# Layer norm inside a fused mixer and expert kernel: per-token mean and deviation spread once a block by TensorE, instead of one shift product a chunk

## The chip, the cores and the metric

The kernel runs on one core of one Trainium2 chip. The metric is the device time of one execution in microseconds (us), and for a version the median of its runs. The kernel before has 2463.25 us, the median of 3 runs (2460.27 to 2468.15).

## The reference, cut to what matters

The input x has 4 sequences of 1024 tokens, 1024 wide, in float32. After a layer norm, two branches are added to x: a gated recurrent mixer and a mixture of 64 experts. The change touches the mixer's second layer norm only.

```python
q = (x @ Wq).reshape(B, S, H, Dh); v = (x @ Wv).reshape(B, S, H, Dh)
# states: states[t] = sigmoid(beta) * states[t-1] + v[t], by head
y = (q * states).reshape(B, S, D)
mu = jnp.mean(y, axis=-1, keepdims=True); var = jnp.var(y, axis=-1, keepdims=True)
y = (y - mu) * jax.lax.rsqrt(var + LN_EPS) * ln_g + ln_b
y = y * jax.nn.silu(x @ Wg)
return y @ Wo
# experts: top 8 of 64 a token, silu(x@w1.T) * (x@v1.T) @ w2, added by weight
```

## The kernel before, in words

The program is written by hand, one instruction list for each engine, tied together by semaphores. Tokens go in 8 blocks j of 512, and channels in 8 chunks m of 128. In the mixer y is held turned, channels on the partitions and tokens along the row (`yb`, eight tiles of 128x512). Every float32 product is made of three: each operand is split into a high part (`_hi`, a rounding copy on ScalarE) and the rest (`_lo`, a subtraction on VectorE, sometimes on GpSimd), and TensorE runs hi*hi, hi*lo and lo*hi (`three`, L1588 to L1590).

A block passes three stages. The **V and Q stage** computes v and q chunk by chunk, scans v and multiplies. The **gate stage** runs eight products `g_proj(j, m)` of 24 matmuls each; meanwhile the layer norm is worked into yb. The **output stage** multiplies by Wo. Blocks 2 to 7 run one expert after another under these stages (`hidden_mm`, `hidden_turn`, `output_mm`, `gather_turn`), on weights that are loaded, split on ScalarE (`piece_hi`, L797) and VectorE (`piece_lo`, L1191) in pieces of 128x1536, three buffers each. Block 0 runs the router under its stages (`router_step`) and block 1 the sorting of the tokens by expert (`list8`, `merge8`).

The layer norm goes like this. GpSimd sums yb and its square over the chunks (`add_sums` into `y_sum`, `q_sum`), TensorE sums over the partitions (`token_sums`), VectorE makes mean and deviation for each token (`token_var`, `token_six`), each in three parts for precision; TensorE turns these six columns into rows (`token_turn`), and ScalarE copies them to `tok6T` (`rows6`, L842). Then for each chunk `shift(j, m)` (L1772) is one matmul of 128x512, its weights a chunk of `ln6T` (rows of -ln_g and ln_b, built once in block 0 by `gain_rows`, eight transposes at L1805 and a copy at L888): it gives, for channel c and token t, -g(c)*mean(t) + b(c)*deviation(t), in one of two PSUM banks by turns (psH in block 0, psY later). VectorE's `shift_in` (L1234) computes yb*g + that, from PSUM; `gate_in` (L1241) multiplies by the gate; ScalarE's `z_hi_of` (L846) and GpSimd's `z_lo_of` (L638) split the result. The factor 1/deviation comes in at the very end (`out_copy`).

The order of every engine is written out by hand: `run(j, e0)` on each engine for blocks 2 to 7 (ScalarE L1003, VectorE L1507, TensorE L1872), and loops over m for blocks 0 and 1 (ScalarE L890 and L949, VectorE L1355 and L1430, TensorE L1807 and L1838). Each engine works through its list in order, so an instruction that waits holds all behind it. In block 1 the loop on TensorE has, behind `g_proj(1, 6)`, a transpose (L1852) that waits for the last `merge8`; on ScalarE it has three `piece_hi` (L957 to L959) at m = 6, behind `ahead`, which needs a loaded weight. TensorE's order at the middle of a gate stage is this one:

```python
g_proj(j, 2)
pe.wait_ge(s_t6, j + 1); pe.wait_ge(s_ys, e + 1)
shift(j, 0); shift(j, 1)
g_proj(j, 3); shift(j, 2); shift(j, 3)
hidden_mm(e + 1, range(3)); g_proj(j, 4); hidden_mm(e + 1, (3,))
shift(j, 4); shift(j, 5); g_proj(j, 5); hidden_turn(e + 1)
shift(j, 6); shift(j, 7); g_proj(j, 6)
pe.wait_ge(s_t, KC * (j + 1))       # all eight shift_in done: psY is free
output_mm(e + 1)
```

Of the kernel before, what the change touches and what calls it, by code (L numbers as in the profile page):

```python
# [39 lines left out]
P = 128  # L40
TB = 512
# [11 lines left out]
def build(nc, x, proj_w, ew, router, lam_in, g_in, b_in, out, batches, seq, experts):  # L53
# [16 lines left out]
    with ctx:  # L70
# [53 lines left out]
        tok6T = place("tok6T", [P, TB], F32R, at_st)  # L124
        sq = place("sq", [P, TB], F32)
        y_sum = place("y_sum", [P, TB], F32)
        q_sum = place("q_sum", [P, TB], F32)
        tok6 = place("tok6", [P, NT, P], F32)
        ln6T = place("ln6T", [P, KC, P], F32R)
        xn = place("xn", [P, KC, P], F32)  # L130
# [39 lines left out]
        nmr = place("nmr", [P, 2, NT], F32)  # L170
        ln2 = place("ln2", [P, 2, KC], F32)
        ln2_hi = place("ln2_hi", [P, 2, KC], F32R)
        ln6 = place("ln6", [P, KC, P], F32)
        l1 = place("l1", [P, SLOTS], F32)
# [67 lines left out]
        s_t6 = sem("s_t6")  # L242
        s_ln = sem("s_ln")
        s_lnT = sem("s_lnT")
        s_l6 = sem("s_l6")
        s_sh = sem("s_sh")
        s_t = sem("s_t")
        s_z = sem("s_z")
# [306 lines left out]
        def _(pool):  # L555
# [24 lines left out]
            pool.memset(mk[:, :, :], 0.0)  # L580
            pool.memset(ln6[:, :, :], 0.0).then_inc(s_clear, 1)
            inv_std(3)
# [152 lines left out]
        def _(act):  # L735
# [140 lines left out]
            for p in range(2 * KC):  # L876
                for k in tiles_under(p)[0]:
                    router_step(k)
                proj_next(0, p + 2)
                if p % 4 == 0 and p > 0:  # L880
                    square(0, p // 4 - 1, 1)
                elif p % 4 == 2:
                    square(0, p // 4, 0)
                for k in tiles_under(p)[1]:
                    router_step(k)
                if p == 1:
                    act.wait_ge(s_lnT, 1)
                    act.activation(ln6T[:, :, :], chunks(psX), ACT.Copy).then_inc(s_l6, 1)  # L888
# [60 lines left out]
            for m in range(KC):  # L949
                if m < KC - 2:  # L950
                    proj_next(1, 2 * KC + m + 2)
                elif m == KC - 2:
                    ahead(1, 3 * KC, pw2_hi)
                gate(1, m)
                if m == KC - 2:
                    ahead(1, 3 * KC + 1, pw2_hi)
                    act.wait_ge(s_ext, LISTED)  # L957
                    for c in range(3):
                        piece_hi(0, c, used=False)  # L959
                if m == 1:  # L960
# [42 lines left out]
            def run(j, e0, last):  # L1003
# [34 lines left out]
                G(4)  # L1038
                gate(j, 2)
                z_hi_of(j, 0)  # L1040
                z_hi_of(j, 1)
                G(5)
                gate(j, 3)
                z_hi_of(j, 2)
                for c in range(3, PIECES):
                    piece_hi(e + 1, c)
                G(6)
                gate(j, 4)
                z_hi_of(j, 3)
# [31 lines left out]
        def _(dve):  # L1081
# [141 lines left out]
            def times_q(j, mm, h):  # L1223
# [62 lines left out]

            def gain_rows():

                dve.wait_ge(s_clear, 1)
                dve.wait_ge(s_par, 16 * N_PAR)  # L1290
                dve.tensor_scalar(ln2[:, 0, :], ln_g[:, :], -1.0, None, ALU.mult)
                dve.tensor_copy(ln2[:, 1, :], ln_b[:, :]).then_inc(s_ln, 1)
                dve.wait_ge(s_ln, 1)
                dve.tensor_copy(ln2_hi[:, :, :], ln2[:, :, :]).then_inc(s_ln, 1)
                dve.wait_ge(s_ln, 2)
                six = ln6[:, :, 0:6].rearrange("p k (i r) -> p i k r", r=3)
                hi = ln2_hi[:, :, :].bitcast(F32)
                for r in (0, 2):
                    dve.tensor_copy(six[:, :, :, r], hi)
                dve.tensor_tensor(six[:, :, :, 1], ln2[:, :, :], hi, ALU.subtract).then_inc(s_ln, 1)  # L1300

            stats_tile(0)
# [33 lines left out]
            for p in range(2 * KC):  # L1336
# [8 lines left out]
                if p == 0:  # L1345
                    gain_rows()
                    shift_of(3)
                    stats_tile(8)
# [236 lines left out]
        def _(pe):  # L1585
# [208 lines left out]
            for p in range(2 * KC):  # L1794
                if p > 0:
                    vq_proj(0, p // 4, p % 4, tiles_under(p)[0])
                for k in tiles_under(p)[1]:
                    if k == NT + 2:
                        pe.wait_ge(s_l6, 1)
                    router_step(k)  # L1800
                if p == 1:
                    pe.wait_ge(s_ln, 3)
                    pe.wait_ge(s_plo, NT + 1)
                    for k in range(KC):
                        o = pe.transpose(psX[:, k // 4, (k % 4) * P:(k % 4 + 1) * P], ln6[:, k, :], ident[:, :])  # L1805
                    o.then_inc(s_lnT, 1)
            for m in range(KC):  # L1807
                g_proj(0, m)
                if m == 0:
                    pe.wait_ge(s_plo, NTILE - KC)  # L1810
                    token_sums(0)
                elif m > 2:
                    shift(0, m - 1)
                router_step(NTILE - KC + m)
                if m == 1:
                    token_turn(0)
                elif m == 2:
                    pe.wait_ge(s_t6, 1)
                    shift(0, 0)
                    shift(0, 1)  # L1820
            shift(0, KC - 1)

# [15 lines left out]
            for m in range(KC):  # L1838
# [5 lines left out]
                elif m == 2:  # L1844
                    pe.wait_ge(s_t6, 2)
                    shift(1, 0)
                    shift(1, 1)
                else:
                    shift(1, m - 1)
# [3 lines left out]
            shift(1, KC - 1)  # L1853
            out_pass(1, 0, 0, range(3))
# [17 lines left out]
            def run(j, e0):  # L1872
# [22 lines left out]
                g_proj(j, 2)  # L1895
                pe.wait_ge(s_t6, j + 1)
                pe.wait_ge(s_ys, e + 1)
                shift(j, 0)
                shift(j, 1)
                g_proj(j, 3)  # L1900
                shift(j, 2)
                shift(j, 3)
                hidden_mm(e + 1, range(3))
                g_proj(j, 4)
                hidden_mm(e + 1, (3,))
                shift(j, 4)
                shift(j, 5)
                g_proj(j, 5)
                hidden_turn(e + 1)
                shift(j, 6)  # L1910
                shift(j, 7)
                g_proj(j, 6)
# [52 lines left out]
```

## Time and profile before

| | us |
|---|---|
| median of 3 runs | 2463.25 (2460.27 to 2468.15) |
| the profiled execution | 2463.97 |
| its span, first to last instruction | 2462.3 |
| TensorE matmuls busy | 2407.1 (98%) |
| VectorE busy | 1615.0 (66%) |
| ScalarE busy | 1316.3 (53%) |
| GpSimd busy | 702.2 (29%) |

PE is TensorE, PEld its weight loads, DVE VectorE, ACT ScalarE, POOL GpSimd, SP the engine that issues most transfers. Matmuls overlap: one takes 0.39 us from start to end, but the next starts long before, so what one costs is read from start to start. The profiled execution lies 0.7 us above the median of the runs, and 1.7 us of it are outside the span. All times below are us from the span's start.

### The profile page before, as it was taken

The numbers are of one execution on the slowest core, as the hardware profiler recorded it, in microseconds if no ns is written. First come the engines' busy times: TensorE is split into PE (matmuls) and PEld (weight loads), VectorE is DVE, ScalarE is ACT, GpSimd is POOL, SyncE is SP. The second block draws the span as 40 slices with busy tenths as digits, with TensorE's granted clock in tenths as the row PEclk, the third lists the DMA queues.
The fourth block names the chain that finished last, engine by engine and source line by source line (L and its number), as shares of the span: only waits on it lengthen the run. The fifth ranks groups of instructions, "written<-read, shape, count | busy, mean of one in ns | idle before, by whom it ended". The sixth has DMA issues, their size and how long they took to land.

```text
span 2462.3 us, 35036 instructions
## 1 busy us (share of the span) xinstructions
PE 2407.1 (98%) x11961; PEld 2084.9 (85%) x11961; DVE 1615.0 (66%) x1672; ACT 1316.3 (53%) x1464; POOL 702.2 (29%) x533
## 2 busy tenths in 40 slices
PE   7999999999999999999999999999999999999997
PEld 6878778888888888888888888888888888888886
DVE  7767798766666666666666666666666576656753
ACT  5667323554456644566445564456655456544654
POOL 3221242232332233222322222232223222323221
PEclk9999999999999999999999999999999999999998
DMA  8886865887769976689776797667986679867686
GB/s 291 291 294 201 252 205 184 291 266 232 230 203 294 301 229 196 223 277 308 220 234 220 253 304 253 230 211 229 320 267 208 220 233 297 276 209 236 221 273 161
DMA packets 143622, 606.09 MB, mean 246 GB/s; under 512 B 20593, under 2 KB 20657, under 8 KB 143025
## 3 DMA queue, kind: packets, MB, share of 16 engines
q1 hardware_dynamic: 116304, 518.91, 59.5%
q0 software_dynamic: 27232, 86.00, 16.3%
q8 instruction: 59, 0.97, 0.2%
q14 instruction: 27, 0.21, 0.0%
HBM read 520.89 MB, written 100.70 MB: 252 GB/s over the span
## 4 chain that ended last, share of the span: by engine, by line
PE 81%; DVE 8%; DMA 4%; ACT 4%; issue 2%; SPq 0%; POOL 0%; ACTq 0%; DVEq 0%; POOLq 0%
PE psA L1588 16%; PE psA L1589 16%; PE psA L1590 16%; PE psH L1588 5%; PE psH L1590 5%; PE psH L1589 5%; DVE ew_lo L1191 3%; PE psY L1588 3%; PE psY L1590 3%; PE psY L1589 3%; ACT ew_hi L797 3%; DMA ew_raw<-ew_dram 2%; PE psX L1722 2%; DVE pw_lo L1186 1%; PE psY L1621 1%
## 5 line engine op out<-in xcount | busy, mean ns | idle before, releaser
L1191 DVE TENSOR_TENSOR ew_lo<-ew_raw,ew_hi 128x1536 fp32r<-128x1536 f32 x384 | 694.0, 1817 | 336.6 <-ACT ew_hi L797 326.2
L797 ACT ACTIVATE ew_hi<-ew_raw 128x1536 fp32r<-128x1536 f32 x384 | 568.3, 1483 | 144.3 <-DMA ew_raw<-ew_dram 81.0
L1588 PE MATMUL psA<-xT_hi,pw_hi 128*128 128x512 f32 (+1 forms) x1544 | 609.0, 394 | 6.1 <-DVE xT_lo L1284 2.2
L1589 PE MATMUL psA<-xT_lo,pw_hi 128*128 128x512 f32 (+1 forms) x1544 | 602.6, 390 | 0.0
L1590 PE MATMUL psA<-xT_hi,pw_lo 128*128 128x512 f32 (+1 forms) x1544 | 601.7, 390 | 0.0
L791 ACT ACTIVATE pw_hi<-pw_raw 128x1024 fp32r<-128x1024 f32 x224 | 235.6, 1058 | 593.5 <-PE psA L1590 580.0
L1588 PE MATMUL psH<-ew_hi,gT_hi 128*128 128x384 f32 x1024 | 345.9, 338 | 4.4 <-DVE ew_lo L1191 4.3
L1186 DVE TENSOR_TENSOR pw_lo<-pw_raw,pw_hi 128x1024 fp32r<-128x1024 f32 x218 | 269.7, 1243 | 117.1 <-ACT pw_hi L791 111.7
L1588 PEld LDWEIGHTS psA<-xT_hi,pw_hi 128*128 128x128 f32 x1544 | 291.5, 189 | 64.8 <-issue 7.4
L1590 PEld LDWEIGHTS psA<-xT_hi,pw_lo 128*128 128x128 f32 x1544 | 291.3, 189 | 61.4
L1590 PE MATMUL psH<-ew_hi,gT_lo 128*128 128x384 f32 x1024 | 343.1, 335 | 0.0
L1589 PE MATMUL psH<-ew_lo,gT_hi 128*128 128x384 f32 x1024 | 342.7, 335 | 0.0
L1589 PEld LDWEIGHTS psA<-xT_lo,pw_hi 128*128 128x128 f32 x1544 | 291.6, 189 | 55.9
L618 POOL TENSOR_TENSOR y_sum<-y_sum,yb 128x512 f32<-128x512 f32 x64 | 116.8, 1826 | 515.7 <-ACT sq L834 515.7
L611 POOL DMA_INDIRECT out_dram<-ys,s_idx x64 | 117.4, 1834 | 371.3 <-ACT w_tab L821 349.8
L1588 PEld LDWEIGHTS psH<-ew_hi,gT_hi 128*128 128x128 f32 x1024 | 192.2, 188 | 18.4 <-DVE ew_lo L1191 13.1
L1589 PEld LDWEIGHTS psH<-ew_lo,gT_hi 128*128 128x128 f32 x1024 | 192.2, 188 | 1.7
L1590 PEld LDWEIGHTS psH<-ew_hi,gT_lo 128*128 128x128 f32 x1024 | 192.2, 188 | 0.0
L1220 DVE TENSOR_TENSOR_SCAN st<-lam,start,psA 128x512 f32<-128x512 f32 x64 | 81.9, 1280 | 120.2 <-PE psA L1590 119.5
L1588 PE MATMUL psY<-ew_hi,hT_hi 128*128 128x512 f32 x384 | 150.1, 391 | 2.5 <-DVE hT_lo L1206 2.5
L1590 PE MATMUL psY<-ew_hi,hT_lo 128*128 128x512 f32 x384 | 150.1, 391 | 0.0
L1589 PE MATMUL psY<-ew_lo,hT_hi 128*128 128x512 f32 x384 | 149.9, 390 | 0.0
(188 smaller groups left out, 3273.3 us busy)
## 6 DMA issues: line engine op xcount, KB each, us to landing
ew_raw<-ew_dram SPq DMA_DIRECT2D x384, 768.0 KB, 6.3
pw_raw<-proj_w_dram SPq DMA_DIRECT2D x256, 512.0 KB, 4.7
xn_scratch<-xt SPq DMA_DIRECT2D x33, 512.0 KB, 4.7
xt<-x_dram SPq DMA_DIRECT2D x32, 512.0 KB, 6.1
out_dram<-x_dram SPq DMA_DIRECT2D x32, 512.0 KB, 5.8
out_dram<-ot POOLq DMA_DIRECT2D x32, 512.0 KB, 8.9
xn<-xn_turned SPq DMA_DIRECT2D x29, 512.0 KB, 4.5
xn_turned<-xraw SPq DMA_DIRECT2D x28, 512.0 KB, 5.3
```

The source lines that it names most:

```text
L611: pool.indirect_dma_start(out, bass.IndirectOffsetOnAxis(ap=s_idx[:, 0:1], axis=0), ys[:, :], None, compute_op=ALU.add).then_inc(s_sc, 16)
L618: pool.tensor_tensor(y_sum[:, :], y_sum[:, :], yb[:, 2 * mm + h, :], ALU.add)
L791: act.activation(dst[:, slot, :, :], pw_raw[:, slot, :, :], ACT.Copy).then_inc(s_pwhi, 1)
L797: act.activation(ew_hi[:, c % 3, :], ew_raw[:, c % 3, :], ACT.Copy).then_inc(s_ewhi, 1)
L1186: dve.tensor_tensor(dst[1][:, slot, :, :], pw_raw[:, slot, :, :], dst[0][:, slot, :, :].bitcast(F32), ALU.subtract).then_inc(s_pwlo, 1)
L1191: dve.tensor_tensor(ew_lo[:, c % 3, :], ew_raw[:, c % 3, :], ew_hi[:, c % 3, :].bitcast(F32), ALU.subtract).then_inc(s_ewlo, 1)
L1220: dve.tensor_tensor_scan(st[:, :], lam[:, bass.ds(m, 1)].to_broadcast([P, TB]), psA[:, 0, :], start[:, bass.ds(m, 1)], ALU.mult, ALU.add). ...
L1588: pe.matmul(dst, l_hi, r_hi_, start=first, stop=False)
L1589: pe.matmul(dst, l_hi, r_lo_, start=False, stop=False)
L1590: return pe.matmul(dst, l_lo, r_hi_, start=False, stop=last)
L1621: o = pe.matmul(psY[:, 0, 2 * P:4 * P].rearrange("p (a b) -> p a b", b=P), r_hl[:, c, :], rt_both[:, :, k % 2, c, :], start=c == 0, stop=c ...
L1722: o = pe.transpose(psX[:, k // 4, (k % 4) * P:(k % 4 + 1) * P], xg[:, k * P:(k + 1) * P], ident[:, :])
```

## The change

The eight shift matmuls of a block become two, `spread`: their weights `sel` are 0 and 1 and just add up the three parts, so that the mean of each token lies on every partition in bank 0, and the deviation in bank 1. VectorE subtracts the mean from yb (`center`, one operand in PSUM); ScalarE scales the deviation by each channel's ln_b (`std_of`) into one of two SBUF tiles `bs`, which lie on top of y_sum and q_sum; VectorE's `shift_in` is then yb*g + bs, both in SBUF. `center` runs one chunk ahead of `shift_in`. In block 0, `gain_rows` on VectorE is gone, the weights are set by four small memsets on GpSimd, and two transposes and a copy of 256 columns are left of eight and 1024.

```diff
+            def std_of(j, m):
+                if isinstance(m, int) and m == 0:
+                    act.wait_ge(s_sh, j + 1)
+                if m >= 2:
+                    act.wait_ge(s_t, KC * j + m - 1)
+                ps = psH if isinstance(j, int) and j == 0 else psY
+                act.activation(bs[:, m % 2, :], ps[:, 1, :], ACT.Copy, scale=ln_b[:, m:m + 1]).then_inc(s_bs, 1)
...
             (ScalarE, block 0)
                 gate(0, m)
                 if m == KC - 2:
                     ahead(0, 3 * KC + 1, pw3_hi)
+                if m >= 3:
+                    std_of(0, m - 1)
+                if m == KC - 1:
+                    std_of(0, m)
                 router_step(NTILE - KC + m)
                 if m == 1:
                     rows6(0)
                 if m == 2:
+                    std_of(0, 0)
+                    std_of(0, 1)
                     z_hi_of(0, 0)
...
             (ScalarE, block 1, behind ahead and the three piece_hi of m = 6)
+                if m == 2:
+                    std_of(1, 0)
+                if m >= 2:
+                    std_of(1, m - 1)
+                if m == KC - 1:
+                    std_of(1, m)
                 if m == 2:
                     z_hi_of(1, 0)
...
             (ScalarE, blocks 2 to 7: two std_of behind each of gate(j, 2), gate(j, 3), gate(j, 4), and here)
                 gate(j, 5)
                 hT_hi_of(e + 1)
+                std_of(j, 6)
+                std_of(j, 7)
                 z_hi_of(j, 4)
...
+            def center(j, m):
+                ps = psH if isinstance(j, int) and j == 0 else psY
+                dve.tensor_tensor(yb[:, m, :], yb[:, m, :], ps[:, 0, :], ALU.subtract).then_inc(s_u, 1)
+
             def shift_in(j, m):
-                dve.wait_ge(s_sh, KC * j + m + 1)
-                ps = psH if isinstance(j, int) and j == 0 else psY
-                dve.scalar_tensor_tensor(yb[:, m, :], yb[:, m, :], ln_g[:, m:m + 1], ps[:, m % 2, :],
+                if m == 0:
+                    dve.wait_ge(s_sh, j + 1)
+                    center(j, 0)
+                if m + 1 < KC:
+                    center(j, m + 1)
+                dve.wait_ge(s_u, KC * j + m + 1)
+                dve.wait_ge(s_bs, KC * j + m + 1)
+                dve.scalar_tensor_tensor(yb[:, m, :], yb[:, m, :], ln_g[:, m:m + 1], bs[:, m % 2, :],
                                          ALU.mult, ALU.add).then_inc(s_t, 1)
...
-            def shift(j, m):
-                if m > 1:
-                    pe.wait_ge(s_t, KC * j + m - 1)
+            def spread(j):
+                pe.wait_ge(s_t6, j + 1)
                 ps = psH if isinstance(j, int) and j == 0 else psY
-                pe.matmul(ps[:, m % 2, :], ln6T[:, m, :], tok6T[:, :], start=True, stop=True
-                          ).then_inc(s_sh, 1)
+                for i in range(2):
+                    o = pe.matmul(ps[:, i, :], sel[:, i, :], tok6T[:, :], start=True, stop=True)
+                o.then_inc(s_sh, 1)
...
             (TensorE: spread where shift(j, 0) and shift(j, 1) were; shift(j, 2) to shift(j, 7) gone, in every block)
```

## Rows read from the trace of the kernel before

**Rows 1.** The page's busy times of three engines: us, share of the span, instructions.
```profile
PE 2407.1 (98%) x11961; PEld 2084.9 (85%) x11961; DVE 1615.0 (66%) x1672; ACT 1316.3 (53%) x1464; POOL 702.2 (29%) x533
```

**Rows 2.** The chain that ended last, in order of time: start, us on the chain, what.
```profile
38.85 0.87 PE psX L1805 x8
...
696.85 0.45 PE psY L1777 x2
```

**Rows 3.** Groups by line and form: count, busy us, mean ns, idle time before.
```profile
L814 ACT ACTIVATE ys<-psY,w_tab 128x512 f32<-128x512 f32 x128 | 88.2, 689 | 91.4 <-PE psY L1590 91.4
...
L1227 DVE TENSOR_TENSOR yb<-psA,st 128x512 f32 x48 | 33.2, 692 | 84.5 <-PE psA L1590 84.5
```

**Rows 4.** Lines L1234 and L1241 alone: ns shortest, median, longest; first and last start.
```profile
L1234 DVE SCALAR_TENSOR_TENSOR yb<-yb,ln_g,psY x56: 734/742/747, 405.8 to 2317.9; 128x512 f32<-128x512 f32 x56
...
L1241 DVE TENSOR_TENSOR yb<-yb,gb x64: 684/690/3387, 206.4 to 2331.8; 128x512 f32<-128x512 f32 x64
```

**Rows 5.** Block 2, gate stage, VectorE in order of time: start, us, line, count.
```profile
703.88 1.63 DVE L1186 TENSOR_TENSOR pw_lo<-pw_raw,pw_hi 128x1024 fp32r<-128x1024 f32 x1 [2.15 <-ACT pw_hi L791]
...
709.06 5.10 DVE L1191 TENSOR_TENSOR ew_lo<-ew_raw,ew_hi 128x1536 fp32r<-128x1536 f32 x3 [1.42 <-ACT ew_hi L797]
...
725.73 1.40 DVE L1234 SCALAR_TENSOR_TENSOR yb<-yb,ln_g,psY 128x512 f32<-128x512 f32 x2
```

**Rows 6.** The same stretch on TensorE, ScalarE and GpSimd, in order of time.
```profile
701.88 2.54 POOL L638 TENSOR_TENSOR z_lo<-yb,z_hi 128x512 fp32r<-128x512 f32 x2 [5.35 <-ACT z_hi L846]
...
702.78 1.06 ACT L791 ACTIVATE pw_hi<-pw_raw 128x1024 fp32r<-128x1024 f32 x1 [0.39 <-PE psA L1590]
...
725.55 1.30 POOL L638 TENSOR_TENSOR z_lo<-yb,z_hi 128x512 fp32r<-128x512 f32 x1 [5.61 <-ACT z_hi L846]
...
729.09 0.39 PE L1588 MATMUL psY<-ew_hi,hT_hi 128*128 128x512 f32 x1
```

**Rows 7.** Block 0, gate stage and after: ScalarE and TensorE in order of time.
```profile
207.12 1.24 ACT L846 ACTIVATE z_hi<-yb 128x512 fp32r<-128x512 f32 x2 [3.77 <-DVE yb L1241]
...
214.09 0.36 ACT L765 ACTIVATE s_sb<-psY 128x256 f32<-128x256 f32 x1
...
217.32 1.03 ACT L751 ACTIVATE xraw<-psX 128x1024 f32<-128x1024 f32 x1 [0.91 <-DMA xn_turned<-xraw]
...
222.56 1.06 ACT L791 ACTIVATE pw_hi<-pw_raw 128x1024 fp32r<-128x1024 f32 x1 [1.38 <-PE psA L1590]
...
248.56 0.47 PE L1588 MATMUL psA<-pw_hi,z_hi 128*128 128x512 f32 x1 [0.71 <-DVE pw_lo L1186]
```

**Rows 8.** Granted clock by stretch: us, busy us of PE, PEld, DVE, ACT, POOL, PEclk.
```profile
54.00:58.00 4.00, 1.37 (x7) 0.79 (x5) 3.96 (x5) 2.47 (x3) 1.61 (x2) 1.00 0.59 241
58.00:62.00 4.00, 3.52 (x22) 3.42 (x23) 3.90 (x10) 3.21 (x6) 0.00 (x0) 0.75 0.74 250
62.00:66.00 4.00, 4.00 (x16) 3.24 (x15) 2.79 (x4) 1.50 (x3) 0.00 (x0) 0.83 0.63 143
...
404.60:424.98 20.38, 20.38 (x92) 16.87 (x91) 19.62 (x42) 7.84 (x12) 5.13 (x4) 1.00 0.56 200
```

**Rows 9.** Block 1, gate stage: VectorE, ScalarE, GpSimd and TensorE in order of time.
```profile
424.56 0.41 DVE L1178 MAX8 lf<-l 64x8 f32<-64x256 f32 x1
...
426.41 0.27 PE L1852 MATMUL psX<-ident,lf 64*128 64x64 f32 x1
...
427.90 4.22 ACT L797 ACTIVATE ew_hi<-ew_raw 128x1536 fp32r<-128x1536 f32 x3
...
431.39 0.23 DVE L1452 CUSTOM_DVE_ANT_0 idx<-kb,kc 128x128 uint16<-128x128 uint16 x1 [0.15 <-DVE kc L1449]
...
434.52 3.99 DVE L1241 TENSOR_TENSOR yb<-yb,gb 128x512 f32<-128x512 f32 x2
...
435.38 2.56 POOL L638 TENSOR_TENSOR z_lo<-yb,z_hi 128x512 fp32r<-128x512 f32 x2
...
439.79 0.47 PE L1588 MATMUL psA<-pw_hi,z_hi 128*128 128x512 f32 x1 [0.88 <-DVE pw_lo L1186]
```

More of the change, by code:

```diff
@@ L125, in build @@
         sq = place("sq", [P, TB], F32)
+        at_ysum = top[0]
         y_sum = place("y_sum", [P, TB], F32)
@@ L128, in build @@
         tok6 = place("tok6", [P, NT, P], F32)
-        ln6T = place("ln6T", [P, KC, P], F32R)
+        sel = place("sel", [P, 2, P], F32R)
+        bs = place("bs", [P, 2, TB], F32, at_ysum)
         xn = place("xn", [P, KC, P], F32)
@@ L170, in build @@
         nmr = place("nmr", [P, 2, NT], F32)
-        ln2 = place("ln2", [P, 2, KC], F32)
-        ln2_hi = place("ln2_hi", [P, 2, KC], F32R)
-        ln6 = place("ln6", [P, KC, P], F32)
+        sel0 = place("sel0", [P, 2, P], F32)
         l1 = place("l1", [P, SLOTS], F32)
@@ L242, in build @@
         s_t6 = sem("s_t6")
-        s_ln = sem("s_ln")
         s_lnT = sem("s_lnT")
@@ L246, in build @@
         s_sh = sem("s_sh")
+        s_u, s_bs = sem("s_u"), sem("s_bs")
         s_t = sem("s_t")
@@ L580, in _ @@
             pool.memset(mk[:, :, :], 0.0)
-            pool.memset(ln6[:, :, :], 0.0).then_inc(s_clear, 1)
+            pool.memset(sel0[:, :, :], 0.0).then_inc(s_clear, 1)
+            pool.wait_ge(s_clear, 1)
+            for i in range(2):
+                for r in (0, 2):
+                    o = pool.memset(sel0[:, i, 3 * i + r:3 * i + r + 1], 1.0)
+            o.then_inc(s_clear, 1)
             inv_std(3)
@@ L887, in _ @@
                     act.wait_ge(s_lnT, 1)
-                    act.activation(ln6T[:, :, :], chunks(psX), ACT.Copy).then_inc(s_l6, 1)
+                    act.activation(sel[:, :, :].rearrange("p i c -> p (i c)"), psX[:, 0, 0:2 * P], ACT.Copy).then_inc(s_l6, 1)
             square(0, KC // 2 - 1, 1)
@@ L1039, in run @@
                 gate(j, 2)
+                std_of(j, 0)
+                std_of(j, 1)
                 z_hi_of(j, 0)
@@ L1043, in run @@
                 gate(j, 3)
+                std_of(j, 2)
+                std_of(j, 3)
                 z_hi_of(j, 2)
@@ L1048, in run @@
                 gate(j, 4)
+                std_of(j, 4)
+                std_of(j, 5)
                 z_hi_of(j, 3)
@@ L1285, in xT_lo_of @@
                                   ALU.subtract).then_inc(s_xlo, 1)
[L1287 to L1300, printed above, removed]
             stats_tile(0)
@@ L1345, in _ @@
                 if p == 0:
-                    gain_rows()
                     shift_of(3)
@@ L1770, in token_turn @@
                 o.then_inc(s_tT, 1)
-            def shift(j, m):
-                if m > 1:
-                    pe.wait_ge(s_t, KC * j + m - 1)
+            def spread(j):
+                pe.wait_ge(s_t6, j + 1)
                 ps = psH if isinstance(j, int) and j == 0 else psY
-                pe.matmul(ps[:, m % 2, :], ln6T[:, m, :], tok6T[:, :], start=True, stop=True
-                          ).then_inc(s_sh, 1)
+                for i in range(2):
+                    o = pe.matmul(ps[:, i, :], sel[:, i, :], tok6T[:, :], start=True, stop=True)
+                o.then_inc(s_sh, 1)
             for k in range(NT):
@@ L1801, in _ @@
                 if p == 1:
-                    pe.wait_ge(s_ln, 3)
+                    pe.wait_ge(s_clear, 2)
                     pe.wait_ge(s_plo, NT + 1)
-                    for k in range(KC):
-                        o = pe.transpose(psX[:, k // 4, (k % 4) * P:(k % 4 + 1) * P], ln6[:, k, :], ident[:, :])
+                    for i in range(2):
+                        o = pe.transpose(psX[:, 0, i * P:(i + 1) * P], sel0[:, i, :], ident[:, :])
                     o.then_inc(s_lnT, 1)
@@ L1811, in _ @@
                     token_sums(0)
-                elif m > 2:
-                    shift(0, m - 1)
                 router_step(NTILE - KC + m)
@@ L1817, in _ @@
                 elif m == 2:
[L1818 to L1821, printed above, removed]
+                    spread(0)
             for i in range(KC // 2):
@@ L1844, in _ @@
                 elif m == 2:
[L1845 to L1849, printed above, removed]
+                    spread(1)
                 if m == KC - 2:
@@ L1852, in _ @@
                     pe.transpose(psX[:, 0, 0:SEL], lf[:, :], ident[0:SEL, 0:SEL]).then_inc(s_lfT, 1)
-            shift(1, KC - 1)
             out_pass(1, 0, 0, range(3))
@@ L1895, in run @@
                 g_proj(j, 2)
-                pe.wait_ge(s_t6, j + 1)
                 pe.wait_ge(s_ys, e + 1)
-                shift(j, 0)
-                shift(j, 1)
+                spread(j)
                 g_proj(j, 3)
-                shift(j, 2)
-                shift(j, 3)
                 hidden_mm(e + 1, range(3))
@@ L1905, in run @@
                 hidden_mm(e + 1, (3,))
-                shift(j, 4)
-                shift(j, 5)
                 g_proj(j, 5)
                 hidden_turn(e + 1)
-                shift(j, 6)
-                shift(j, 7)
                 g_proj(j, 6)
```

## The prediction

> **What bounds the kernel now.** First the busy times: TensorE's matmuls fill 98% of the span, VectorE's work 66%, ScalarE's 53%, GpSimd's 29% [rows 1]. That suggests that time taken off TensorE comes off the end, and that work added to the others is covered. The chain that ended last gives the price of TensorE's work: two shift matmuls stand on it with 0.45 us, so 0.225 us each, and eight small transposes with 0.87, so 0.109 each [rows 2]. But an average over the span hides stages, so next I read the gate stages, the only place where the change acts. In block 2 VectorE and ScalarE wait for TensorE again and again (the rows' idle times in brackets) [rows 5, 6]: there is cover, and the question is how much. In block 1 VectorE is busy for 19.62 of 20.38 us while the merge runs, so there is none [rows 8]. In block 0 TensorE itself waits at the end for a subtraction of VectorE [rows 7].
>
> **What is removed.** In each of 8 blocks six matmuls, 6 x 0.225 = 1.36 us, 10.9 us in all; at the start six transposes, 0.65 us, in a stretch where TensorE streams without idle time, so I count them in full. The gain rows and their copy on VectorE and ScalarE go too; TensorE doesn't wait there, so they count nothing. The four small memsets on GpSimd I count as nothing: they are behind a wait of GpSimd for VectorE and nothing near them is late; if that cover fails they cost a few tenths.
>
> **What is added.** In each block eight subtractions with a PSUM operand on VectorE, like the product at L1227 (692 ns; back to back they start 0.60 apart), and eight scaled copies out of PSUM on ScalarE, like L814 (689 ns, 0.58 apart) [rows 3]: 4.8 and 4.6 us a block. No DMA is added or moved. New waits: ScalarE's scaled copy stands behind the gate in ScalarE's list, where before `shift_in` needed TensorE alone; so whatever ScalarE has ahead of it now holds `shift_in`, and behind that the z parts, the weight conversions and, where TensorE waits for them, TensorE.
>
> `shift_in` changes its third operand from PSUM to SBUF, and no row shows that form. Below: like L1234 with PSUM, 734 to 747 ns whatever GpSimd does. Above: like `gate_in`, which has two SBUF inputs, 690 ns alone and up to 3387 ns when GpSimd's z_lo runs beside it [rows 4, 9]. I take 0.655 start to start, held while z_lo runs, since `gate_in` has the same kinds of operands.
>
> The Trainium skill (SBUF — State Buffer, Who interferes with whom) states that a VectorE instruction with two SBUF inputs contends with a GpSimd instruction that reads SBUF, one of them blocking fully, which speaks against this operand's move. By it the sum stays as below; by the PSUM rows it would be 1.5 us less (0.25 a block in six blocks), 2469.9.
>
> **Blocks 2 to 7** (read in block 2). The two scaled copies on ScalarE (1.2) and three subtractions on VectorE (1.8) come ahead of the first gates. The first two z_hi end at about 704.1, and ScalarE starts the weight conversion there, not at 702.78; z_lo of GpSimd then runs until 706.2, and VectorE's weight subtraction ends at 707.3, not 705.5 [rows 5, 6]. Two more subtractions: the three expert pieces start at 711.8 instead of 709.06 and the first is done at 713.5; TensorE needs it at 714.3, so that holds. The last piece ends at 716.7; then conversion, gate, z_hi, silu: `hidden` at 719.65. Then two subtractions, two shifts, a gate and a piece, to 724.9; weights to 726.05, hT_lo to 726.5; the last subtraction to 727.1; `shift_in` of chunk 6 is held by z_lo until 727.4, and chunk 7 ends at 728.65 instead of 725.73 + 1.40 = 727.13. TensorE waits for just that ahead of `output_mm`: it started at 729.09 and could now start at 729.09 - 1.36 = 727.73. So it waits 0.95 us and **0.4 us** of 1.36 is left: -2.4 us in six blocks. Bounds: -1.36 a block (no wait) to +0.6 (a wait of 2).
>
> **Block 0.** Three subtractions put the first z_hi at 208.9 instead of 207.12, one scaled copy is 0.58 more ahead of the router copies, and the router's s_sb comes at 216.6 instead of 214.09: +2.5 [rows 7]. TensorE waits for it, some 4 us instead of none. From there ScalarE sets the pace, one more copy a chunk against idle stretches of 0.91 and 1.38 us [rows 7], and VectorE's weight subtraction, for which TensorE starts at 248.56, comes 2.5 later. So **+2.5**, the six matmuls already in it. Bounds 0.8 (those idle stretches take more) and 4.
>
> **Block 1.** Behind 404.6 VectorE has no idle time [rows 8], and six subtractions lie ahead of the last merge: it ends at 424.97 + 3.6 = 428.6. TensorE, at 426.41 before, is at 425.8 now and waits 2.8 us ahead of the last gate product [rows 9]. The weight that ScalarE's `ahead` needs is requested by the same late subtraction; the three expert conversions behind it run from 431.3 instead of 427.90, end at 435.5, and only then comes the scaled copy of chunk 5. Before, nothing of `shift_in` stood behind them. So the token list (idx) comes at 438.6 instead of 431.39, GpSimd's gather and its last z_lo 7 later, and the weight for which TensorE started at 439.79 some 6 to 7.3 later, by whether the last gate is held for one z_lo or for two. Before, it was held for two, though it started ahead of the first: 3.99 for two gates, of which 1.3 would do alone [rows 9]. I take **+6.7**; bounds 4 and 8.
>
> **The clock.** Ahead of 58.5 TensorE was idle for 3.3 us (1.37 busy of the 4 us of that stretch); then the granted clock was 0.75 and 0.83 of full in the next two stretches, that is, it ran a part of them at 1.2 instead of 2.4 GHz: 1.0 + 0.7 = 1.7 us lost [rows 8]. The new stalls of about 4 us in block 0 and 3 and 6 in block 1 can bring the same. For each block 0 to 1.7 us; I take 1.0, since part of it falls on time that TensorE waits anyway.
>
> **The sum.** -0.65 - 2.4 + (2.5 + 1.0) + (6.7 + 1.0) = +8.15 us. The profiled execution has 2463.97 us, 0.7 above the median of 2463.25; the stalls are of its trace, but hold for any run. 2463.25 + 8.15 = **2471.4 us**. About 0.3% (7.4 us, the bounds 2455.9 and 2470.6) can be told from no change. The forecast lies just past it.
>
> **Rivals.**
> 1. *Covered everywhere* (not slower): VectorE and ScalarE hide their additions in every block, and TensorE keeps all: 2463.25 - 10.9 - 0.65 = 2451.7. For it: 98% against 66%. It decides if the merge of block 1 isn't held up by its six subtractions; against it, VectorE's 19.62 of 20.38 [rows 8]. Chance 0.08.
> 2. *Covered in blocks 2 to 7 alone*: `shift_in` of chunk 7 ends before 727.7, which needs about 1 us off the walk above. -0.65 - 8.2 + 3.5 + 7.7 = +2.4: 2465.6, no change. Chance 0.24.
> 3. *The last shift later still*: VectorE and GpSimd hold one another at more places, a z_lo (1.3) more, and `output_mm` waits 2 us in each of six blocks: +0.6 each. -0.65 + 3.6 + 3.5 + 7.7 = +14.2: 2477.4, slower. Chance 0.26.
>
> That the change doesn't do what it says can't well be: the matmuls are gone from TensorE's list.
>
> **How the numbers follow.** The forecast's case has 0.38, its own range 2467.5 to 2475; as it lies near the bound, 0.22 of that is slower and 0.16 no change. With rival 3, slower is 0.48; with rival 2 and the 0.04 left over, no change 0.44; faster 0.08. The range takes in rivals 2 and 3 with their spread, and leaves out rival 1 and the ends of both sides: 2461 to 2480.
>
> **What would show it.** In the profile after: 16 spread matmuls; VectorE and ScalarE some 44 and 37 us busier. For each step: TensorE idle ahead of `output_mm` in blocks 2 to 7, about 1 us, put down to VectorE's `shift_in`; in block 0 idle ahead of the fold of the router, put down to ScalarE's s_sb; in block 1 two stalls, at the transpose of the merged list (3 us) and ahead of the output stage (6 us), and the scaled copy of chunk 5 right behind three expert conversions. `shift_in` longer than 0.75 us where z_lo runs. Wrong, if there is no wait ahead of `output_mm` (then rival 2), or if block 1 shows no second stall.

## The result, and the profile after

The changed kernel takes 2470.29 us (median of 11 runs, 2465.52 to 2474.24), the kernel before in the same session 2462.69 (11 runs, 2460.27 to 2468.15). The ratio is 1.0026, with a 95% interval of 1.0017 to 1.0035: about 6.4 us slower (4.2 to 8.6; the two medians are 7.6 apart), on the border of what can be told from no change. The forecast was 2471.4. The profiled execution has a span of 2466.5 us.

The busy times, as [rows 1] before (page of the changed kernel):

```profile
PE 2399.5 (97%) x11907; PEld 2076.0 (84%) x11907; DVE 1651.8 (67%) x1730; ACT 1348.9 (55%) x1528; POOL 700.9 (28%) x537
```

TensorE is no longer at 98%: there is less for it to do, and it waits more. VectorE is 36.8 us busier and ScalarE 32.6, where 44 and 37 were forecast. The new instructions, grouped by line and shape (changed kernel; durations are minimum, median and maximum in ns):

```profile
L1266 DVE TENSOR_TENSOR yb<-yb,psY x56: 675/680/682, 405.4 to 2322.9; 128x512 f32<-128x512 f32 x56
L1277 DVE SCALAR_TENSOR_TENSOR yb<-yb,ln_g,bs x64: 740/745/754, 204.3 to 2324.2; 128x512 f32<-128x512 f32 x64
L856 ACT ACTIVATE bs<-psY,ln_b x56: 669/688/702, 404.5 to 2321.1; 128x512 f32<-128x512 f32 x56
```

The subtraction (L1266) and the scaled copy (L856) cost what their nearest rows said [rows 3]; `shift_in` (L1277) with its third operand in SBUF costs 740 to 754 ns where it had 734 to 747 with PSUM [rows 4], and none of the 64 is held.

Where the time went is seen by taking the same matmul of TensorE in two traces and subtracting the starts. The table does that at four places (times of the kernel before: 183 us, ahead of block 0's gates; 404, in block 1's gate stage, behind its third gate product and the spread products; 485, in block 1's output stage; 2448, TensorE's last matmul), and gives the three differences. So the column of block 1 starts with its fourth gate product. Each line is one profiled execution: the stretch ahead of 183, which has nothing of the change but its start, already scatters from -3.9 to +0.9, and lines with the same code in a column differ there by up to 4.1 us in block 0, 0.8 in block 1 and 3.6 in blocks 2 to 7. The other lines belong to the experiments below.

```
us later than in the kernel before    at 183  at 404  at 485  at 2448 | block 0  block 1  blocks 2-7
the changed kernel                     -2.0    -0.4    +7.6    +4.2  |  +1.6     +8.0     -3.4
e1 block 1 put back                    -2.4    -1.8    -1.9    -3.0  |  +0.6     -0.1     -1.0
e2 blocks 0 and 1 put back             -0.6    -1.1    -1.1    -5.6  |  -0.5      0.0     -4.6
e3 wait ahead of output_mm             +0.0    +1.3    +9.1    +4.3  |  +1.2     +7.8     -4.8
e4 merge early                         +0.9    +2.8   +11.5    +9.2  |  +1.9     +8.7     -2.3
e5 scaled copy first                   -0.4    +1.7    +5.6    +2.8  |  +2.1     +3.9     -2.8
e6 merge and gate                      -2.8    -2.4    +1.3    -0.8  |  +0.3     +3.7     -2.0
e7 merge, gate and wait                -0.5    +3.6    +8.0    +1.6  |  +4.1     +4.5     -6.5
e8 0 and 1 put back, wait              -2.3    -2.6    -2.5    -7.1  |  -0.3     +0.1     -4.6
e9 block 1 without subtractions        -0.2    +2.7    +7.8    +5.5  |  +2.9     +5.1     -2.3
e10 block 1 without scaled copies      -3.9    -3.9    -0.2    -3.4  |   0.0     +3.7     -3.2
e11 block 1 put back, wait             -1.2    +0.9    +1.0    -4.8  |  +2.1     +0.1     -5.8
```

**Block 1** loses 8 us. The waits of TensorE there, of the changed kernel and then of the kernel before (columns: who waited for what, us in total, times, longest):

```profile
PE psA L1615 <- ACT gb L843: 2.6, 1, 2.6
PE psX L1870 <- DVE lf L1212: 2.5, 1, 2.5
PE psA L1615 <- DVE pw_lo L1220: 1.7, 2, 1.5
```

```profile
PE psA L1588 <- DVE pw_lo L1186: 0.9, 1, 0.9
PE psA L1588 <- ACT gb L838: 0.4, 1, 0.4
```

6.8 us against 1.3. The changed kernel's windows around them (columns: stretch, its length, then busy us and instructions of each engine, the granted clock, the DMA share):

```profile
428.00:430.00 2.00, 1.76 (x7) 1.45 (x8) 0.68 (x2) 2.00 (x4) 1.30 (x1) 0.92 0.38 156
430.00:433.00 3.00, 3.00 (x8) 2.32 (x8) 2.75 (x3) 3.00 (x3) 0.00 (x0) 0.50 0.30 72
...
438.40:440.40 2.00, 2.00 (x8) 1.65 (x9) 2.00 (x3) 1.08 (x2) 1.46 (x1) 0.88 0.00 0
440.40:443.50 3.10, 3.10 (x9) 2.40 (x8) 3.10 (x4) 0.00 (x0) 2.58 (x2) 0.53 0.26 35
```

Behind each of the two longer waits the granted clock falls to half: 0.08 x 2 + 0.50 x 3 + 0.12 x 2 + 0.47 x 3.1 = 3.4 us lost to it. Counted on TensorE, with waits 5.5 more, clock 3.4 and six products of 0.225 fewer, that is +7.5 of the 8.0.

That count is not yet a cause. What sets the end of this stretch is the third piece of the output stage, whose weights come along VectorE and ScalarE (changed kernel, the timelines of VectorE, ScalarE, VectorE and TensorE):

```profile
441.65 2.88 DVE L1284 TENSOR_TENSOR yb<-yb,gb 128x512 f32<-128x512 f32 x2
444.51 1.99 ACT L796 ACTIVATE pw_hi<-pw_raw 128x1024 fp32r<-128x1024 f32 x2
445.58 2.60 DVE L1220 TENSOR_TENSOR pw_lo<-pw_raw,pw_hi 128x1024 fp32r<-128x1024 f32 x2 [1.04 <-ACT pw_hi L796]
447.20 0.47 PE L1615 MATMUL psA<-pw_hi,z_hi 128*128 128x512 f32 x1 [1.48 <-DVE pw_lo L1220]
```

That matmul started at 439.79 before; with the 0.4 us by which this trace is ahead at 404, it is 7.8 later, and up to 485 only 0.2 is added. The chain that ended last has no instruction of TensorE between 403 and 447.20. So in this execution the clock cost block 1 next to nothing: a faster TensorE would have waited longer for the same weights. In the trace of e3 (below), which has the same block 1, the weights come 6.2 later, and another 1.7 is lost behind them.

Why VectorE is late there: one chunk of its list, start to start (changed kernel, VectorE's timeline; the fifth row opens the first of three merge rounds, the last row the next chunk).

```profile
412.59 1.23 DVE L1220 TENSOR_TENSOR pw_lo<-pw_raw,pw_hi 128x1024 fp32r<-128x1024 f32 x1
413.73 0.68 DVE L1266 TENSOR_TENSOR yb<-yb,psY 128x512 f32<-128x512 f32 x1
414.33 0.74 DVE L1277 SCALAR_TENSOR_TENSOR yb<-yb,ln_g,bs 128x512 f32<-128x512 f32 x1
415.11 0.69 DVE L1284 TENSOR_TENSOR yb<-yb,gb 128x512 f32<-128x512 f32 x1
415.72 0.41 DVE L1212 MAX8 lf<-l 64x8 f32<-64x256 f32 x1
...
418.61 1.23 DVE L1220 TENSOR_TENSOR pw_lo<-pw_raw,pw_hi 128x1024 fp32r<-128x1024 f32 x1
```

6.02 us a chunk, without idle time. A gate product of TensorE is 24 matmuls of 0.227, 5.45 us. Before, VectorE had 0.60 less, 5.42, and TensorE one product of 0.225 more, 5.67: the change turned a spare quarter of a microsecond a chunk into a deficit of 0.57. And here is why ScalarE passes the delay on (changed kernel, ScalarE's timeline):

```profile
430.80 4.22 ACT L802 ACTIVATE ew_hi<-ew_raw 128x1536 fp32r<-128x1536 f32 x3
434.92 0.67 ACT L856 ACTIVATE bs<-psY,ln_b 128x512 f32<-128x512 f32 x1
437.21 0.63 ACT L860 ACTIVATE z_hi<-yb 128x512 fp32r<-128x512 f32 x1 [1.61 <-DVE yb L1284]
437.74 0.58 ACT L843 ACTIVATE gb<-psA 128x512 f32<-128x512 f32 x1
```

The scaled copy of chunk 5 waits behind three expert conversions; its `shift_in` and gate on VectorE follow, then z_hi, and only then the last gate (L843), for which TensorE waited from 435.8 to 438.37.

**Blocks 2 to 7**: the wait ahead of `output_mm`, in block 2 (changed kernel, TensorE's timeline, then VectorE's):

```profile
735.09 0.39 PE L1617 MATMUL psA<-xT_hi,pw_lo 128*128 128x512 f32 x1
736.09 0.50 PE L1615 MATMUL psY<-ew_hi,hT_hi 128*128 128x512 f32 x1 [0.61 <-DVE yb L1277]
```

```profile
734.03 0.68 DVE L1266 TENSOR_TENSOR yb<-yb,psY 128x512 f32<-128x512 f32 x1
734.63 1.41 DVE L1277 SCALAR_TENSOR_TENSOR yb<-yb,ln_g,bs 128x512 f32<-128x512 f32 x2
```

From 735.09 to 736.09 is 1.00 where two matmuls are otherwise 0.23 apart: 0.77 us lost, in each of six blocks (0.74 to 0.78). TensorE waits for the two `shift_in` that end at 736.04, though the last instruction that reads psY, the subtraction at 734.03, was over at 734.71 (ScalarE's last scaled copy at 732.8).

**Block 0**: TensorE's waits between 183 and 404 us, changed kernel and then the kernel before:

```profile
PE psY L1667 <- ACT s_sb L770: 3.9, 1, 3.9
PE psA L1615 <- DVE pw_lo L1220: 3.1, 4, 0.9
PE psA L1615 <- ACT ot L868: 1.6, 1, 1.6
PE psH L1796 <- DVE tok L1311: 1.0, 1, 1.0
```

```profile
PE psA L1588 <- DVE pw_lo L1186: 4.0, 4, 1.6
PE psA L1588 <- DVE xT_lo L1284: 2.2, 1, 2.2
PE psH L1777 <- DVE yb L1234: 1.0, 1, 1.0
PE psH L1769 <- DVE tok L1268: 0.9, 1, 0.9
```

The new wait of 3.9 us for s_sb is there, but the sum rises only from 8.1 to 9.6: the wait of 1.0 for a `shift_in` is gone with the shift products, and three waits of the block's output stage, 4.5 us together, are 3.0. I read that as work that was late being awaited only once; no run separates it.

### The profile page after: what moved, and what is told of

The parts are those of the page before. It is cut to its first block, busy times and chain, and to the rows that moved or that the text cites. A ratio compares the mean times of both kernels' runs of the same rounds, so it can differ in the third digit from the quotient of the medians.

```text
span 2466.5 us, 35117 instructions
## 1 busy us (share of the span) xinstructions
PE 2399.5 (97%) x11907; PEld 2076.0 (84%) x11907; DVE 1651.8 (67%) x1730; ACT 1348.9 (55%) x1528; POOL 700.9 (28%) x537
## 4 chain that ended last, share of the span: by engine, by line
PE 77%; DVE 9%; ACT 5%; DMA 4%; issue 3%; SPq 0%; POOL 0%; DVEq 0%; ACTq 0%; POOLq 0%
PE psA L1615 15%; PE psA L1616 15%; PE psA L1617 15%; PE psH L1615 5%; PE psH L1617 5%; PE psH L1616 5%; DVE ew_lo L1225 4%; PE psY L1615 3%; PE psY L1617 3%; PE psY L1616 3%; ACT ew_hi L802 3%; DMA ew_raw<-ew_dram 2%; PE psX L1749 2%; DVE pw_lo L1220 1%; DMA xn_turned<-xraw 1%
```

## The experiments

All were timed in five rounds beside the kernel before, which had 2463.07 (e1 to e4), 2463.09 (e5 to e8) and 2463.63 us (e9 to e11).

**e1 and e2, blocks put back.** Both keep the six rows of gains beside the two spread products, and choose by block; the set that is needed second is turned by TensorE behind block 1's first gate product.

```
 def shift_in(j, m):         # center and std_of are left out for such a block
+    if j in OLD:            # e1: (1,)   e2: (0, 1)
+        dve.wait_ge(s_sh, ...)
+        dve.scalar_tensor_tensor(yb[:, m, :], yb[:, m, :], ln_g[:, m:m + 1], ps[:, m % 2, :], ...)
+        return
...
-    spread(1)
+    shift(1, 0); shift(1, 1)      and shift(1, m - 1) in each later chunk
```

> Block 1 alone goes back to the eight six-row products; blocks 0 and 2 to 7 keep the two spread products. It adds eight small transposes in block 1 (0.9 us). Theory (the two new stalls of block 1 cost 8.0 us by the two traces): 8.0 - 0.9 = 7.1 us faster than the changed kernel, 2463.2, level with the kernel before (ratio 0.9995 to 1.0005), and TensorE's waits for the merged list, for the gate ahead of the output stage and for the weights of its second piece are gone. Rival (the loss is spread over the whole run, by the clock or the transfers, and the stalls of block 1 fall on time that would be lost anyway): 2467 to 2470.

Measured: 2462.38 us, ratio 0.9995 (0.9986 to 1.0005), 7.9 below the changed kernel. TensorE's waits from 404 to 485 us:

```profile
PE psA L1653 <- DVE pw_lo L1236: 0.9, 1, 0.9
PE psA L1653 <- ACT gb L854: 0.2, 1, 0.2
```

They are those of the kernel before, and the column for block 1 in the table is -0.1. Block 1's gates alone account for the whole loss (blocks 0 and 2 to 7 nearly cancel); the rival falls.

> Blocks 0 and 1 go back to the six-row products; blocks 2 to 7 keep the two spread products. Theory (block 0's new stall of 4 us is made up for in its own output stage, as the two traces show it, and blocks 2 to 7 save 0.5 us each): within 1 us of the run with block 1 alone put back, and 2 to 3 us below the kernel before (2459.5 to 2461). Rival, the term of the prediction (block 0 costs 2.5 + 1.0): 3.5 us faster than the run with block 1 alone put back. A second rival (blocks 2 to 7 save nothing): level with the kernel before.

Measured: 2460.67 us, 0.9989 (0.9980 to 0.9997), 1.7 below e1. That lies between the theory (within 1 us) and the rival (3.5), and the scatter of the runs is as large as the difference: the intervals of the two ratios overlap. The table has more to say on block 0: the ten traces with the new block 0 have +1.7 in its column in the mean, the two with the old one -0.5 and -0.3. So block 0 costs something, but half of the forecast. The second rival falls: blocks 2 to 7 alone make the kernel faster, by 2.7 us by the ratio (0.7 to 4.9).

**e3, TensorE's wait.**

```
-                pe.wait_ge(s_t, KC * (j + 1))
+                pe.wait_ge(s_u, KC * (j + 1))
+                pe.wait_ge(s_bs, KC * (j + 1))
                 output_mm(e + 1)
```

> The changed kernel, with TensorE's wait ahead of output_mm in blocks 2 to 7 put on the last subtraction and the last scaled copy, which are all that reads psY now, in place of the last shift_in. Theory (the 0.77 us of idle time there in each of six blocks is the whole reason why 1.36 us of removed products brings only 0.5): no idle time there, 6 x 0.77 = 4.6 us faster than the changed kernel, 2465.7, ratio to the kernel before 1.0012. Rival (VectorE is late next: TensorE then waits at a later place for the piece or the weights behind that shift_in): 0 to 2 us faster, with a new wait of TensorE for VectorE within 10 us behind output_mm.

Measured: 2467.2 us, 1.0011 (1.0000 to 1.0021), 3.1 below the changed kernel. TensorE's waits from 485 to 2420 us, of the changed kernel, then of e3:

```profile
PE psH L1615 <- DVE ew_lo L1225: 3.9, 24, 0.2
PE psY L1615 <- DVE yb L1277: 3.6, 6, 0.6
PE psA L1615 <- DVE pw_lo L1220: 1.9, 5, 0.7
```

```profile
PE psH L1615 <- DVE ew_lo L1225: 4.5, 26, 0.3
PE psA L1615 <- DVE pw_lo L1220: 3.5, 5, 1.2
```

The six waits for `shift_in` are gone, and 2.2 us of them come back as waits for expert pieces and for weights of the output stage. So both had a part: 4.6 were removed, 3.1 are kept by the runs and 2.4 by the traces. The same edit on e2 gives 3.6 (e8), on e1 3.7 (e11), on e6 1.4 (e7); by the ratios, each run against the kernel before beside it, the four are 3.7, 2.5, 3.9 and 3.4.

**e4, the merge alone.**

```
-        MERGE_G = (3, 3, 3, 3, 3, 1, 0, 0)
+        MERGE_G = (3, 6, 3, 3, 1, 0, 0, 0)
```

> The changed kernel, with three of the sixteen merge rounds of block 1 moved from behind chunks 4 and 5 to behind chunk 1, where VectorE is idle for 3.23 us. Theory (the merge is late by the six subtractions ahead of it): the wait of 2.7 us ahead of the transpose of the merged list goes, and the half clock behind it, 3 to 4.5 us faster than the changed kernel (2466 to 2467.3); the second stall, ahead of the output stage, stays at 2.7 us, as ScalarE's three weight conversions still stand ahead of the scaled copy of chunk 5. Rival (the two stalls are one delay: what is gained at the first is waited for at the second): 0 to 1 us faster, and the second stall 5 us.

Measured: 2470.29 us, 1.0025 (1.0015 to 1.0035): nothing. TensorE's waits from 404 to 485 us:

```profile
PE psA L1615 <- ACT gb L843: 5.9, 1, 5.9
...
```

The wait for the merged list is gone and the wait for the last gate has grown by as much. The rival was right: my theory took two waits in a row for two delays.

**e5 and e6, ScalarE's list.** e5 leaves the merge and puts `std_of(1, 5)` ahead of the conversions; e6 has e4's merge, and the last gate moved ahead as well.

```
 e5, at m == KC - 2                         e6, at m == KC - 2
     ahead(1, 3 * KC + 1, pw2_hi)               ahead(1, 3 * KC + 1, pw2_hi)
+    std_of(1, m - 1)                       +   std_of(1, m - 1)
-    for c in range(3):                     -   for c in range(3):
+    for c in range(2):                     -       piece_hi(0, c, used=False)
         piece_hi(0, c, used=False)         +   piece_hi(0, 0, used=False)
                                            +   gate(1, KC - 1)
 behind std_of(1, KC - 1)
+    piece_hi(0, 2, used=False)             +   piece_hi(0, 1); piece_hi(0, 2)
```

> The changed kernel, with block 1's scaled copy of chunk 5 moved ahead of ScalarE's three weight conversions, and the third of these behind the scaled copies of chunks 6 and 7. The merge stays as it is. Theory (after the first stall, TensorE waits for the gate of chunk 7, which ScalarE reaches only after the conversions, that scaled copy and the z part that depends on it): the gate starts 1.6 us earlier (a conversion less ahead of it, and the 1.6 us that ScalarE waited for VectorE are filled), the second stall is 1.1 instead of 2.7 us, 1.6 to 3 us faster than the changed kernel: 2467.3 to 2468.7. Rival (the stall's end is set by VectorE's late merge alone): within 1 us of the changed kernel.

> The changed kernel with three merge rounds moved to chunk 1, as in the run before that moved only these, and ScalarE's list in block 1 reordered: the scaled copy of chunk 5 and the last gate come ahead of two of the three weight conversions and of the z part of chunk 5. Theory (one delay with two causes in a row: the merge on VectorE, then ScalarE's list; taken away alone, the first only moves the wait to the second): the stall ahead of the output stage falls from 6.0 us to under 1.5, and with it the half clock behind it, 4.5 to 6.5 us faster than the changed kernel: 2464 to 2466. Rival (VectorE's chain of eight subtractions, products and merges is late whatever ScalarE's order): the stall stays above 4 us, within 2 us of the changed kernel.

Measured: e5 2467.55 us, 1.0018 (1.0009 to 1.0027), 2.7 below the changed kernel; e6 2466.53 us, 1.0018 (1.0009 to 1.0027), 3.8 below. By the ratios both are 2.0 below, with intervals that overlap the changed kernel's, so for the size the table's column for block 1 (3.9 and 3.7 in place of 8.0) says more. TensorE's waits from 404 to 485 us, e5 and then e6:

```profile
PE psX L1872 <- DVE lf L1214: 2.6, 1, 2.6
PE psA L1617 <- ACT gb L843: 0.7, 1, 0.7
...
```

```profile
PE psA L1619 <- DVE pw_lo L1224: 3.4, 2, 3.2
PE psA L1619 <- ACT gb L843: 0.9, 1, 0.9
```

In e5 the wait for the gate falls from 2.6 to 0.7, as expected: that ScalarE's order sets it is shown. In e6 the gate's wait falls from e4's 5.9 to 0.9, but 3.2 us turn up one step later, at the weights of the third output piece: ScalarE converts them (436.96) behind z_hi of chunk 6, and that waits for VectorE, which has the token list, an expert piece and the last subtraction, shifts and gates to do first (431.14 to 436.4). The theory had the right causes and missed a third place for the same delay; its 4.5 us were too many.

**e7 and e8, combined.**

> The run with merge and gate reordered, and TensorE's wait ahead of output_mm on the last subtraction and scaled copy as well. Theory (the stalls of block 1 and those of blocks 2 to 7 are independent): the two gains add, 8 to 10 us faster than the changed kernel, 2460 to 2462, 1 to 3 us below the kernel before. Rival (what one gains the other gives back): 2464 to 2466.

> Blocks 0 and 1 with the six-row products, blocks 2 to 7 with the two spread products and TensorE's wait ahead of output_mm on the last subtraction and scaled copy. Theory (in blocks 2 to 7 nothing else is late): 3.1 us (as that edit gave by itself) to 4.6 us (all six waits) below the run with blocks 0 and 1 put back: 2456.1 to 2457.6, ratio to the kernel before 0.997 to 0.998. Rival (the saving is taken back behind it by late weights): 2459 to 2461.

Measured: e7 2465.17 us, 1.0004 (0.9994 to 1.0015): in the rival's range, so the theory missed. The rival's reason, that one takes back what the other gains, is not borne out: by the ratios e7 lies 3.4 below e6, as much as the same edit gives elsewhere; only the medians are 1.4 apart. The theory rested on 4.5 to 6.5 us for e6, which gave less. The trace of e7 is 4.1 later in block 0, where nothing differs from e6 (+0.3); what delayed that one execution stays open. e8: 2457.04 us, 0.9979 (0.9970 to 0.9989), as expected: it beats both kernels, the one before by 5 (ratio) to 6 us (medians).

**e9 and e10, one half of block 1's additions each.**

```
 e9:  def center(j, m):                      e10: def std_of(j, m):
+         if j == 1: return                  +        if j == 1: return
                                             and in shift_in, for j == 1, yb[:, m, :] in place of bs[:, m % 2, :]
```

> The changed kernel without the eight subtractions of VectorE in block 1 (its shift_in takes the uncentred chunk). Theory (one delay, set by VectorE's merge first and by ScalarE's order behind it): the stall ahead of the merged list goes, the one ahead of the output stage grows from 2.7 to 4.5 us or more, and the end moves by 0 to 1.5 us: 2469 to 2470.5. Rival (the subtractions alone cost block 1 its 8 us): both stalls go, 2462 to 2464.

> The changed kernel without the eight scaled copies of ScalarE in block 1 (its shift_in adds the chunk itself in place of the scaled deviation). Theory: the merge is as late as before, so the first stall stays at 2.5 to 2.7 us; the second, for the gate of chunk 7 behind the scaled copy of chunk 5, falls under 1 us, 2.5 to 5 us faster than the changed kernel: 2465.5 to 2468. Rival (VectorE alone sets both): second stall above 2 us, within 1.5 us of the changed kernel.

Measured: e9 2466.54 us, 1.0011 (1.0002 to 1.0020); e10 2466.63 us, 1.0017 (1.0008 to 1.0026). TensorE's waits from 404 to 485 us, e9 and then e10:

```profile
PE psA L1618 <- ACT gb L843: 3.8, 1, 3.8
PE psA L1618 <- DVE pw_lo L1220: 1.4, 1, 1.4
```

```profile
PE psX L1874 <- DVE lf L1214: 2.5, 1, 2.5
PE psA L1619 <- ACT gb L843: 0.7, 1, 0.7
...
```

e10 came as expected. e9 fits neither case: the list's wait is gone, as in e4, but the gate's is 3.8, not 5.9. By the table the subtractions cost 8.0 - 5.1 = 2.9 us of block 1, the scaled copies 8.0 - 3.7 = 4.3; together 7.2 of 8.0, so they nearly add. What fits both: in e4 ScalarE's weight conversions, which keep step with VectorE, still stand 6.02 us apart (419.66 to 425.68), in e9 5.44 (412.05 to 417.49); moving merge rounds relieves only the end of the row, taking 0.60 a chunk away relieves all of it. That reading was made after the fact; no run tests it.

**e11, block 0 alone.**

> As the run with blocks 0 and 1 put back and TensorE's wait on the last reader of psY, but block 0 with the two spread products. Theory (block 0's stall is mostly made up for in its own output stage): 0 to 1.7 us above that run, 2457 to 2458.7, ratio to the kernel before 0.998. Rival, the prediction's term for block 0 (2.5 + 1.0): 2460.5 or more.

Measured: 2458.7 us, 0.9979 (0.9970 to 0.9988), 1.7 above e8 by the medians, at the edge of the theory; the two ratios are the same. One such pair can't tell 1.7 from nothing, but both pairs and the table's column stay below the rival's 3.5.

## Why the prediction was right

By the runs the change is worth +8.0 (block 1, table and e1) +1.7 (block 0, mean of its column; e1 against e2 and e11 against e8 by the medians) -2.7 (blocks 2 to 7, mean of the eight kernels in the table with the wait as it was, -1.0 to -4.6) -0.65 (start, taken as forecast, not measured) = +6.4 us, which is also what the ratio says. The forecast was +8.15. The stages came out with the signs that were forecast and for the causes named; that the sum came as near as it did is partly luck, since block 0 was put too high and the path of block 1, by this trace, too low. Term by term:

- **The start**, -0.65: not to be told from the scatter ahead of 183 us.
- **Block 0**, +2.5 and +1.0 for the clock: this is the term that was mis-sized most, 1.7 against 3.5. Up to the fold it held: s_sb starts 13.55 us behind the one of the tile before (200.95 to 214.50) where it was 11.13 (202.96 to 214.09), 2.4 later; TensorE waited 4.06 us start to start, for just that. What failed is the sentence that from there ScalarE sets the pace and the delay stays to the end of the block: the waits of the output stage shrank instead (2.3 us more idle time from 205 to 250 us, 0.8 less from 250 to 297; with the six products that is some 0.2 where 2.5 stood). Counted from 183, TensorE is 4.7 us late at the first output piece (251.25, before 248.56), 3.1 at 292 and 1.5 at 300. The clock went 1.7 us worse by the count, not 1.0: it was 0.92 in the first of these stretches where it had been 1.00 (0.08 x 45 = 3.6 us), and 1.00 in the second where it had been 0.96 (0.04 x 47 = 1.9 us given back: in the trace of the kernel before the wait of 2.2 us at 292 was followed by four us at 0.57, in the changed kernel the 1.6 there by none).
- **Block 1**, +6.7 and +1.0: 8.0 measured. The path is the one that was walked: the late list (wait 2.7 us start to start, forecast 2.8), the three conversions, the scaled copy of chunk 5, the token list, the last gates, the weights of the third output piece. With the 0.4 us by which the trace is ahead taken off, the walk had the conversions from 430.9 and the token list at 438.2; they came at 430.80 and 437.92. The weights were to be 6 to 7.3 later, taken as 6.7; they were 7.8 later in the changed kernel's trace, where the first of the two last gates was held and z_hi and the weights' conversion stand behind it, and 6.2 in e3's, where it was not. Half clock there was, 3.4 us by the count where 1.0 stood, but in the first of these traces it fell on time that TensorE would have waited anyway. So it is a path 1.1 short and a clock term not needed there that make 7.7 against 8.0. The second wait was forecast as one of 6 us, ahead of the output stage; it came as 2.6 at its start, for the last gate, and 1.5 at the third piece. The walk followed the scaled copy of chunk 5 into VectorE and the token list, and left out what else waits on ScalarE behind it: the last gate itself. e5, e6 and e10 show that the cause named (that copy behind three conversions) was right.
- **Blocks 2 to 7**, -2.4: -2.7. The wait ahead of `output_mm` is there in each block, put down to `shift_in`, 0.77 us where 0.95 stood: the walk had the last `shift_in` end at 728.65, and it ends at 736.04, 728.46 without the 7.6 us of delay ahead of block 2. Six times 1.36 - 0.77 is 3.5; the changed kernel's own trace has 3.4, the mean of the eight 2.7.
- **The operand in SBUF.** No `shift_in` was held, 740 to 754 ns in all 64, so the hold that I took did not happen. Whether one would be held behind a z_lo that is well under way, no run shows: in no trace does a `shift_in` start more than 0.25 us ahead of the end of a running z_lo (chunk 6 of block 2 starts at 734.63, 0.18 us ahead of it, and is not longer). In block 2 one starts while GpSimd is free, 0.23 us ahead of a z_lo (VectorE, then GpSimd, changed kernel):

```profile
717.49 0.74 DVE L1277 SCALAR_TENSOR_TENSOR yb<-yb,ln_g,bs 128x512 f32<-128x512 f32 x1
```

```profile
717.72 1.68 POOL L643 TENSOR_TENSOR z_lo<-yb,z_hi 128x512 fp32r<-128x512 f32 x1 [3.90 <-ACT z_hi L860]
```

It is z_lo that takes longer, 1.68 us instead of 1.30. The Trainium skill (SBUF — State Buffer, Who interferes with whom) says that the order of issue decides who blocks; this pair agrees, and I had read only that the two contend, not who yields.

**The rivals.** The first (covered everywhere) falls with block 1. The second (covered in blocks 2 to 7 alone) falls with the six waits, though e3 shows how near it was: with TensorE's wait on the right instruction most of the cover is there. The third (the last shift later still) falls with 0.77 instead of 2 us.

## What to carry to other kernels

Work added to an engine that is 66% busy is not covered where that engine runs without gaps: compare, stage by stage, the time that each engine's list takes for one chunk (here 6.02 against 5.45, before 5.42 against 5.67), since a saving on the bounding engine and a cost on the next one can cross. When several waits follow one another, remove one alone and look at the next before pricing either: the same delay may be waiting there. And when the readers of a buffer change, move the wait that frees it to the new last reader: that was worth about 3 us here, and the change itself was worth having only in the six blocks with cover (e8).

## What was not expected of the hardware

More half clock followed the waits than was forecast, though not all of it cost time: two waits of 2.5 and 2.6 us in block 1 were followed by stretches of 3 us at 0.50 and 0.53, together 3.4 us (both ahead of a further wait, which would have been longer without them), and the wait of 3.9 us in block 0 by these two (changed kernel, windows with the columns as above):

```profile
214.90:218.00 3.10, 3.09 (x15) 3.09 (x16) 3.00 (x5) 2.61 (x5) 1.27 (x1) 0.50 0.83 337
218.00:222.00 4.00, 4.00 (x15) 3.43 (x15) 3.97 (x6) 3.73 (x5) 0.19 (x1) 0.57 0.68 167
```

That is the lower of TensorE's two levels, 1.2 GHz, for most of 7 us: 3.1 x 0.50 + 4.0 x 0.43 = 3.3 us lost, nearly as much as the wait.

The order of issue does not explain every hold: in block 1 of the changed kernel two `gate_in` (L1284) start at 441.65, 0.43 us ahead of the z_lo at 442.08, and take 2.88 us where two alone take 1.3 (the first of them 2.28); z_lo keeps its 1.29. In e6 the same two gates start at 435.70, again 0.43 ahead of z_lo (436.13), behind the same indirect DMA of GpSimd, and take 1.29; there it is GpSimd that yields, with 1.98 for this z_lo. In e3, where block 1's code is that of the changed kernel, the gates start at 443.30, once more 0.43 ahead (443.73), and it comes out as in e6: 1.29, and 4.29 for two z_lo. What decides between them stays open.
